# One graph-and-hypergraph kernel: the first eight pairs and the end of its last layer reordered, and its head rearranged

### What does this kernel compute?

```python
def _gc_layer(x, adj, W):
    return jnp.concatenate([x, adj @ x], axis=1) @ W

h = relu(layernorm(x))                        # x 4096 x 256, adj 4096 x 4096
h = relu(_gc_layer(h, adj, W1))
x = x + relu(_gc_layer(h, adj, W2))
h = relu(layernorm(x))
head = (adj > 0) / max(sqrt(row sums of (adj > 0)), 1e-12)
inc = adj + head
x = x + (inc @ h) / (row sums of inc)
```

### What does the change do?

In the last layer, pair 3 no longer goes through the pair step: its two chunks are loaded as single chunks into the ring and made one by one, the first ahead of pair 0, into two free tiles. VectorE's order for the first eight pairs is written out by hand; the sum of the last block's x comes after pair 1, and the sums and squares of its layer norm move from VectorE to ScalarE. The finish of block 6 moves from the fifth to the eighth pair of the last block, and the last block gets its own tiles for x and for the row degrees. In the head the first weight and the second block's x are loaded without a wait, x and chunks are loaded by turns, the second block is turned, split and multiplied in halves as the first was, VectorE and ScalarE take the first weight earlier, and the identity is turned 28 times at the start instead of 16.

```diff
+EARLY_PAIR = 3
...
-LAST_TURN, LAST_STATS, LAST_ROOT, LAST_RSTD, LAST_NORM, LAST_SPLIT = 1, 2, 3, 3, 4, 5
+LAST_TURN, LAST_SUM, LAST_SQUARE, LAST_NORM = 1, 4, 5, 6
...
-WARM = 16
+WARM = 28
+
+HALVED = 2
...
-        rd_row = acc[:, 0:BW]
+        early_place = [acc[:, :], made_3[:, :]]
+
+        rd_row, rd_last = acc[:, 0:BW], acc[:, BW:CW]
+        x_last = made_3[:, :].rearrange("p (k n) -> p k n", k=K)
         rn_first = nat[:, :, :].rearrange("p t d -> p (t d)")[:, 0:BW]
...
-            return (raw_first[:, 2:4, :], raw_first[:, 0:2, :], raw[:, 1:3, :], raw[:, 3:5, :],
+            return (raw_first[:, 2:4, :], raw_first[:, 0:2, :], raw[:, 3:5, :], raw[:, 1:3, :],
                     raw_last[:, 0:2, :], raw_last[:, 2:4, :])[i % PAIR_RING]
...
             for t in range(0, IT, 2):
                 sp.dma_start(x_all[:, 0, t, :], x_rows[0, :, t, :]).then_inc(x_first[t], 16)
-            for t in range(IT):
-                sp.wait_ge(x_first[t], 16)
-            sp.dma_start(w_raw[0], w[W_ORDER[0][0], :, :, :]).then_inc(w_loaded[0], 16)
             sp.dma_start(x_all[:, 1, :, :], x_rows[1, :, :, :]).then_inc(x_loaded[0], 16)
+
+            def load_chunk(n):
+                sp.dma_start(raw_at(n), adj_t[n // NC % NB, n % NC, :, :]).then_inc(raw_full[raw_slot(n)], 16)
+
             for i in range(1, X_LOADS):
                 sp.dma_start(x_all[:, 2 * i:2 * i + 2, :, :], x_rows[2 * i:2 * i + 2, :, :, :].rearrange(
                     "b p t d -> p b t d")).then_inc(x_loaded[i], 16)
-
-            def load_chunk(n):
-                sp.dma_start(raw_at(n), adj_t[n // NC % NB, n % NC, :, :]).then_inc(raw_full[raw_slot(n)], 16)
-
-            for n in range(RING):
-                load_chunk(n)
+                load_chunk(2 * i - 2)
+                if 2 * i - 1 < RING:
+                    load_chunk(2 * i - 1)

...
+            def load_early_chunk(s):
+                n = 2 * CHUNKS + s
+                sp.wait_ge(hi_ready, n - RING + 1)
+                sp.wait_ge(lo_ready, n - RING + 1)
+                sp.dma_start(raw_at(n), adj_t[0, chunks_of(EARLY_PAIR)[s], :, :]).then_inc(raw_full[raw_slot(n)], 16)
+
             def load_early_rows(j):
                 if j == 0:
                     sp.wait_ge(w_lo_ready, 4)
@@ -434,8 +448,11 @@
                 while early < PIECES and early_at(early) + 1 <= n:
                     load_early_rows(early)
                     early += 1
-            for i in range(4):
-                load_pair(i)
+            load_pair(0)
+            for s in range(2):
+                load_early_chunk(s)
+            load_pair(1)
+            load_pair(2)
             for i in range(4, NB * NP):
                 load_pair(i)
                 while late < PIECES and i >= (late_at(late - LATE_RING) + 5 if late >= LATE_RING else 7):
...
                 sp.wait_ge(xblk_ready, 2 * NB + k)
-                sp.dma_start(out[NB - 1, :, k * BW:(k + 1) * BW], xblk[:, k, :]).then_inc(last_stored, 16)
+                sp.dma_start(out[NB - 1, :, k * BW:(k + 1) * BW], x_last[:, k, :]).then_inc(last_stored, 16)
             sp.wait_ge(last_stored, 16 * K)

         @block.gpsimd
...
                     pool.wait_ge(made_done, 3 * NB)
-                    pool.wait_ge(made_stored[0], 16 * place_uses(0))
+                    pool.wait_ge(lo_ready, first(EARLY_PAIR) + 2)
                 if b == 7:
                     store_row(5, row_late, rd_mem, DEGREE_GROUPS[2])
                 if b:
                     fetch(b - 1)
                 if b == 4:
                     store_row(4, row_late, rd_mem, DEGREE_GROUPS[1])
+                if b == NB - 1:
+                    pool.dma_start(x_last.rearrange("p k n -> p (k n)"), x1_mem[b, :, :]).then_inc(last_loaded, 16)
+                    pool.dma_start(rd_last, rd_mem[b:b + 1, :].partition_broadcast(P)).then_inc(last_loaded, 16)
                 if b:
                     store_out(b - 1)
-            fetch(NB - 1)

         @block.scalar
         def _(act):
...
                                          scale=rstd[:, n:n + 1]).then_inc(normed, 1)

-            def first_h(half):
+            def half_h(b, half):

                 if half == 0:
-                    act.wait_ge(first_turned, 1)
+                    act.wait_ge(first_turned, b + 1)
                 else:
-                    act.wait_ge(turned_done, 1)
-                nc.scalar.activation(half_of(head_h_of(0)[HI], half), first_turned_of(half), ACT.Copy
+                    act.wait_ge(turned_done, b + 1)
+                nc.scalar.activation(half_of(head_h_of(b)[HI], half), half_turned(half), ACT.Copy
                                      ).then_inc(first_hi if half == 0 else h_hi_ready, 1)

             def head_h(b):
                 if b == 0:
+                    return
+                if b < HALVED:
                     for half in range(2):
-                        first_h(half)
+                        half_h(b, half)
                     return
                 act.wait_ge(turned_done, b + 1)
                 if b >= HEAD_RING:
...
             def split_pair(i):
-                if pair_made(i):
+                if i == EARLY_PAIR:
+                    act.wait_ge(early_made, 2)
+                elif pair_made(i):
                     act.wait_ge(pair_full[i % PAIR_RING], 16 * pair_loads(i))
                 else:
                     act.wait_ge(inc_ready, steps(i))
@@ -717,17 +740,24 @@
                                              ).then_inc(hi_ready, 1)
                     return
                 act.wait_ge(chunk_done, max(2 * CHUNKS, first(i - HI_PAIRS) + 2))
+                if i == EARLY_PAIR:
+                    for s in range(2):
+                        nc.scalar.activation(hi_pair(i)[:, s, :], early_place[s], ACT.Copy).then_inc(hi_ready, 1)
+                    return
                 nc.scalar.activation(hi_pair(i), pair_at(i), ACT.Copy).then_inc(hi_ready, 2)

             for t in range(1, IT, 2):
                 act.dma_start(x_all[:, 0, t, :], x_rows[0, :, t, :]).then_inc(x_first[t], 16)
+            act.dma_start(w_raw[0], w[W_ORDER[0][0], :, :, :]).then_inc(w_loaded[0], 16)
             act.wait_ge(const_step, 2)
             nc.scalar.activation(col_b[:, 0:2], ones[:, :], ACT.Sqrt)
             nc.scalar.activation(ones_r[:, :], ones[:, :], ACT.Copy).then_inc(ones_ready, 1)
             ln_root(1, ONE)
+            split_w(0)
             head_norm(0)
+            half_h(0, 0)
             ln_root(2, OTHER)
-            split_w(0)
+            half_h(0, 1)
             for b in range(NB):
                 head_h(b)
                 if b + 1 < NB:
...
             for i in range(NB * NP):
+                if i == LAST_SQUARE:
+                    for part in range(2):
+                        square_rows_of_x(2 * NB, part)
                 split_pair(i)
-                if i == LAST_ROOT:
+                if i == LAST_SUM:
+                    for part in range(2):
+                        sum_rows_of_x(2 * NB, part)
+                if i == LAST_SQUARE:
                     ln_root(NB + LN_HEAD, ONE)
                 if i == LAST_NORM:
                     for part in range(2):
@@ -826,18 +862,20 @@
             def head_sums(b):
                 return ln_sums([x_all[:, b, t, :] for t in range(IT)], b % 2 * IT)

-            def first_h(half):
+            def half_h(b, half):
                 if half == 0:
-                    dve.wait_ge(first_hi, 1)
+                    dve.wait_ge(first_hi, b + 1)
                 else:
-                    dve.wait_ge(h_hi_ready, 1)
-                high, low = (half_of(part, half) for part in head_h_of(0))
-                lo_of(low, first_turned_of(half), high).then_inc(first_lo if half == 0 else h_lo_ready, 1)
+                    dve.wait_ge(h_hi_ready, b + 1)
+                high, low = (half_of(part, half) for part in head_h_of(b))
+                lo_of(low, half_turned(half), high).then_inc(first_lo if half == 0 else h_lo_ready, 1)

             def head_h(b):
                 if b == 0:
+                    return
+                if b < HALVED:
...
                 dve.wait_ge(made_step, k + 1)
                 nc.vector.tensor_tensor(place, raw_at(n), place, ALU.add).then_inc(made_ready, 1)

+            def early_chunk_step(s):
+
+                n = 2 * CHUNKS + s
+                place = (0, 3)[s]
+                dve.wait_ge(raw_full[raw_slot(n)], 16 * raw_loads(n))
+                dve.wait_ge(rn_loaded[0], 16 * rn_loads(2 * NB))
+                dve.wait_ge(made_stored[place], 16 * place_uses(place))
+                nc.vector.scalar_tensor_tensor(out=wide(early_place[s]), in0=wide(raw_at(n)), scalar=0.0,
+                                               in1=scale_of(2 * NB), op0=ALU.is_gt, op1=ALU.mult
+                                               ).then_inc(early_step, 1)
+
+            def early_chunk_sum(s):
+                dve.wait_ge(early_step, s + 1)
```

(128 more changed lines are left out.)

### What does the profiler show before the change?

One profiled execution on the slowest core, in us unless ns is written; L12 is line 12 of the kernel. 1 busy time (PEld: TensorE's weight loads), 2 busy tenths in 40 slices (PEclk: granted clock), 3 DMA queues, 4 the chain that ended last, 5 costly groups with the idle time before them and its releaser, 6 DMA issues.

```text
span 1187.5 us, 14920 instructions
## 1 busy us (share of the span) xinstructions
PE 1166.4 (98%) x5365; PEld 972.6 (82%) x5365; DVE 992.8 (84%) x926; ACT 625.6 (53%) x829; POOL 59.2 (5%) x111
## 2 busy tenths in 40 slices
PE   6999999999999999999999999999899999999997
PEld 5888888888888888888888888887788888888886
DVE  7977878778887788888988888887989989888985
ACT  5655656555565543354454545544466666665331
POOL 0000000000000000000000000000000000000000
PEclk7999999999999999999999999999999999999999
DMA  8878888888898868899998999999899999998531
GB/s 331 278 240 316 306 321 311 312 312 300 313 323 307 312 227 305 310 318 315 307 333 306 317 335 312 313 325 349 321 379 359 367 379 362 344 384 312 201 133 62
DMA packets 102616, 363.83 MB, mean 306 GB/s; under 512 B 11280, under 2 KB 11856, under 8 KB 102544
## 3 DMA queue, kind: packets, MB, share of 16 engines
q1 hardware_dynamic: 88688, 314.09, 74.0%
q0 software_dynamic: 13568, 48.54, 11.5%
q10 hardware_dynamic: 288, 0.26, 0.1%
HBM read 305.14 MB, written 57.70 MB: 306 GB/s over the span
## 4 chain that ended last, share of the span: by engine, by line
PE 94%; DVE 3%; issue 1%; DMA 1%; ACT 0%; ACTq 0%; SPq 0%; DVEq 0%
PE main L1141 30%; PE main L1142 30%; PE main L1143 30%; PE made L1143 1%; PE made L1141 1%; PE made L1142 1%; DVE lo_last L790 1%; PE made L1218 1%; DMA x_all<-x_rows 1%; DVE stats L798 0%; PE turned L1163 0%; DVE lo L790 0%; PE turned L1195 0%; DVE raw_first L930 0%; DVE raw L930 0%
## 5 line engine op out<-in xcount | busy, mean ns | idle before, releaser
L1143 PE MATMUL main<-lo,g_hi 128*128 128x512 f32 x1280 | 498.9, 390 | 0.0
L1141 PE MATMUL main<-hi,g_hi 128*128 128x512 f32 x1200 | 469.7, 391 | 1.2 <-DVE lo_last L790 1.2
L1142 PE MATMUL main<-hi,g_lo 128*128 128x512 f32 x1200 | 467.0, 389 | 0.0
L790 DVE TENSOR_TENSOR lo<-raw,hi 128x1024 fp32r<-128x1024 f32 x256 | 313.0, 1223 | 125.8 <-PE main L1143 121.7
L706 ACT ACTIVATE hi<-raw 128x1024 fp32r<-128x1024 f32 x256 | 270.3, 1059 | 278.3 <-PE main L1143 217.7
L1143 PEld LDWEIGHTS main<-lo,g_hi 128*128 128x128 f32 x1280 | 240.6, 188 | 50.6
L1141 PEld LDWEIGHTS main<-hi,g_hi 128*128 128x128 f32 x1200 | 225.3, 188 | 49.0 <-issue 2.2
L1142 PEld LDWEIGHTS main<-hi,g_lo 128*128 128x128 f32 x1200 | 225.4, 188 | 45.1
L866 DVE SCALAR_TENSOR_TENSOR acc<-raw,acc 128x1024 f32<-128x1024 f32 x120 | 146.1, 1218 | 0.7
L1141 PE MATMUL main<-hi_last,g_hi 128*128 128x512 f32 x336 | 132.4, 394 | 5.8 <-DVE lo_last L790 3.8
L1142 PE MATMUL main<-hi_last,g_lo 128*128 128x512 f32 x336 | 132.0, 393 | 0.0
(11 more groups left out here) (151 smaller groups left out, 1119.1 us busy)
## 6 DMA issues: line engine op xcount, KB each, us to landing
raw<-adj_t SPq DMA_DIRECT2D x280, 512.0 KB, 5.9
rows_late<-adj_rows SPq DMA_DIRECT2D x64, 512.0 KB, 7.9
inc_mem<-made SPq DMA_DIRECT2D x46, 512.0 KB, 6.6
h_old<-h_mem POOLq DMA_DIRECT2D x32, 512.0 KB, 6.7
nat<-adj_rows SPq DMA_DIRECT2D x32, 512.0 KB, 6.0
xblk<-adj_rows SPq DMA_DIRECT2D x32, 512.0 KB, 5.5
raw_first<-inc_mem SPq DMA_DIRECT2D x22, 512.0 KB, 6.6
raw_first<-adj_t SPq DMA_DIRECT2D x22, 512.0 KB, 6.1
```

Source lines behind the costliest of these rows:

```text
L790: return nc.vector.tensor_tensor(dest, value, high.bitcast(f32), ALU.subtract)
L1141: nc.tensor.matmul(dest, stationary[HI], moving[HI], start=start, stop=False)
L1142: nc.tensor.matmul(dest, stationary[LO], moving[HI], start=False, stop=False)
L1143: return nc.tensor.matmul(dest, stationary[HI], moving[LO], start=False, stop=stop)
```

### What were the times without the change?

| what | value |
|---|---|
| median of 3 runs | 1190.08 us (1187.56 to 1192.07) |
| profiled execution, its time | 1189.32 us |
| profiled execution, its span | 1187.5 us |
| PE busy | 1166.4 us (98%) |
| DVE busy | 992.8 us (84%) |
| ACT busy | 625.6 us (53%) |
| granted TensorE clock, mean | 0.991 |

### What did the forecast say?

TensorE, busy for 98% of the span, bounds the kernel; only waits and slow matmuls can go. The terms 4.8 + 1.5 + 3.8 + 2.0 = 12.1 us would give 1178; with one left for new waits, 1179 us, 1174 to 1185.5.

### Faster or slower?

The kernel now needs 1.0% less time.

The changed kernel takes 1177.70 us (median of 6 runs, 1176.86 to 1178.64), the kernel before 1189.87 us (6 runs beside it, 1187.56 to 1192.07): a ratio of 0.9898, 95% interval 0.9885 to 0.9911, 12.2 us less. The profiled execution took 1176.86 us, its span is 1175.1 us, and PE is busy for 1164.9 us (99%) at a mean granted clock of 0.995.

What follows compares the result with a forecast made beforehand.

Steps and rivals of the forecast that it cites:

- The bound: Whole kernel: TensorE is busy for 98% of the span, no matmul goes away, only waits and slow matmuls can be won.
- the last layer's start: First eight pairs of the last layer: low parts come one to two microseconds early, saving 4.8 us waits, 1.5 us slow clock.
- the order of VectorE's work: Last layer's start: each low part goes ahead of work nobody awaits; named first, within the 4.8 and 1.5 us.
- The end: Last layer's end: 2.4 us of finishing work moves behind the last low part, saving 2.3 us wait and 1.5 us slow clock.
- The head: Second block's product, waiting 2.7 us for h: weight comes sooner, halves let TensorE begin after half a low part; 2 us.
- The turns of the identity: Kernel start: the 28 turns fill an idle stretch and cost little.
- the reserve: Whole kernel: one microsecond of the 12.1 us sum left for new small waits.
- the strongest way to end slower: Layer's start: VectorE waits for ScalarE's sums, low parts come later, early loads crowd first x; about 1193 us; slower 0.03.

### Why was the prediction right, and the terms that were mis-sized?

**The bound.** I said that TensorE is busy throughout, that no matmul goes away, and that only waits and the slow matmuls behind them can be won. That held: the time fell by 12.2 us, from 1189.87 to 1177.70 (I gave 1179, 1174 to 1185.5), and TensorE's busy time by only 1.5 us, 1166.4 to 1164.9; the twelve added turns of the identity put 2.6 us into its idle start (3.46 us of turns before, 6.02 after).

**The main cause: the last layer's start, 7.2 us of the 12.5 between the two profiled executions.** TensorE can begin a pair of chunks only when VectorE has written the pair's low part. Before, it stood three times among the first eight pairs because that low part was late (1.52, 1.21 and 2.06 us); after the change it stands there no more, and the low parts come 0.8 to 3.7 us early, where I had said one to two. I had added 4.8 us of waits and 1.5 us of slow clock, 6.3 us. So this term was 0.9 us too small. The slow clock measured 1.7: behind the third wait nine starts took 3.72 us (850.95 to 854.67), where nine at 0.23 take about 2.0. Most of the rest, about 0.7, is by my estimate what the count of idle leaves out: it runs from a matmul's printed end, some 0.16 us after its successor could start (0.39 us printed, 0.23 apart), three times.

**Which part of it did this.** I named the order of VectorE's work first, then that half of pair 3 is made before pair 0 and that the statistics of the layer norm go to ScalarE. The runs weigh them the other way. With the old order put back but pair 3 begun ahead of pair 0 and the statistics on ScalarE, only 1.5 us of this stretch came back. With these two undone and low parts kept first, 4.1 us came back: VectorE kept up for six pairs and was 1.84 us late at the seventh, and the clock fell behind that. With the statistics alone back on VectorE, 0.5 us at most came back. So by elimination what carries the start is above all that VectorE works on pair 3 while it used to stand idle for TensorE, before the stretch in which it is short of time; the order makes the early pairs fit. Undoing either costs less than the whole 7.2 us, and the two costs, 1.5 and 4.1, do not add up to it. Pair 3 alone put back was not tried, so its share is argued and not measured.

The slow clock is what nearly doubled the price of such waits. In the last layer's rows matmuls of 512 columns start 0.43 us apart in the slow stretches behind a wait and 0.23 us apart elsewhere, the granted clock of the stretch from 815 to 866 us was 0.97 before and 1.00 after, and in this layer the fall came behind waits of 1.84 to 2.27 us and did not show behind the shorter ones, 0.44 to 1.52. The Trainium skill, "TensorE: Matmul & The Clock Gate", section "Part 1: The HAM clock gate", says that this gate gives one of two rates, 1.2 or 2.4 GHz; the trace agrees, as 0.43 is about twice 0.23 and the granted clock was 0.50 from 12 to 16 us and 1.00 from 866 to 1110.

**The end, 3.9 us.** I said that 2.4 us of work to finish the block before, ahead of three low parts, made the wait of 2.3 us, and that the slow clock behind it cost 1.5: 3.8 us. With these two operations alone put back, the wait returned with 2.27 us, and the stretch from the last turn of the row degrees to VectorE's last operation took 59.6 us as before the change, against 55.7. Right in cause and size. Only about 0.15 us is to spare there now.

**The head: the step that failed.** I counted 2.0 us because the weight would come sooner and the second block's product could begin after half a low part. In the two profiled executions the gain up to the second graph layer's first turn of the row degrees was 1.4 us (592.3 to 590.9). In four kernels that differ from the changed one only later, that point came at 592.0 to 592.6, which is no gain, and the product began at 21.50 to 22.24 us where it began at 20.50 in the changed kernel and at 22.04 before. The medians leave the head about 1.1 us (12.2 less 7.2 and 3.9), an estimate; one profile of the kernel before can't settle it. The halves worked as I said: the product begins at 20.50, before the second half's low part ends at 21.04. The step that failed is that an earlier issue brings the weight sooner. Issued 2.7 us earlier it landed later, at 7.6 to 9.4 us against about 7.0, and since ScalarE now takes it before it normalizes the first block, a late weight also delays the normalization (8.17 to 9.91 us against 6.92). With the first block normalized ahead of the weight that began at 6.95, but VectorE then waited for the second block's x until 8.52, and the time stayed at 1177.37 us. With the later loads held until both had landed, neither landed sooner (1177.62 us). The Trainium skill, "DMA: Bandwidth & Descriptors", section "Issuing engines are not separate DMA queues", says that transfers begun by different engines run on the same 16 DMA engines, so that starting them from several saves only issue time. The trace agrees in this: issued 2.7 us earlier and from ScalarE's queue, the weight landed no earlier.

**The turns of the identity.** I said that 28 instead of 16 fill idle time and cost little. They ended at 7.6 us, before the first block's x was ready at 8.80, so they cost nothing here. The granted clock was 1.00 from 8 to 10 us, where it was 0.53 before, but the product that followed at 11.73 us ran at half clock, 0.50 granted from 12 to 16 us, as before the change, so a gain from them isn't seen.

**The sum and the reserve.** The sum of the terms was 12.1 us and the time fell by 12.2, but that closeness is partly luck: the start brought 0.9 us more than I counted and the head less. I had held back 1 us for new small waits; none came in the last layer. What I named as the strongest way to end slower did not come either: VectorE did not wait for ScalarE's sums (its operation on the mean starts at 837.03, as the addition ahead of it ends), and the first x needed 2.7 to 2.9 us to land, 2.8 to 3.0 before.

### What carries over to other kernels?

When an in-order engine is late at the start of a stage, add up its durations against the moments at which its results are needed, pair by pair (such sums gave waits of 0.7, 0.5 and 2.4 us here where 0.44, 0.50 and 1.84 were measured): this tells whether a new order is enough or whether work has to move into the idle time before the stage. Where slow matmuls follow a wait of TensorE in the trace, add them to it: waits of 1.84 to 2.27 us cost 1.7 to 1.9 times their length here. Before moving a load ahead, look at when it lands and not at when it is issued.

### What did the runs show of the hardware that was not expected?

A load of 256 KB issued at 1.66 us took 6.5 us to land with only 1 MB issued before or beside it (the kernel in which the later loads are held), where the same load issued at 4.37 us, after the first x had landed, took 2.6 us. Over 6 to 8 us the DMA engines' busy share in that kernel was only 0.22, so they were not full while the load was still under way. The second block's x was slower in the same way, 6.4 us against 3.5. The cause was not found.
